# A prologue in another order: ones in two parts, tokens in 2 KB rows, chunks overlapped, maxima turned before the seam

**Trace summary.** One profiled execution on the slowest core, in us unless ns is written; L12 is line 12 of the kernel. 1 busy time (PEld: TensorE's weight loads), 2 busy tenths in 40 slices (PEclk: granted clock), 3 DMA queues, 4 the chain that ended last, 5 costly groups with the idle time before them and its releaser, 6 DMA issues. The chain is left out here.

```text
span 518.3 us, 14146 instructions; the slowest of 8 cores (513.4 to 518.3 us)
## 1 busy us (share of the span) xinstructions
PE 471.3 (91%) x5047; PEld 350.1 (68%) x5047; DVE 434.5 (84%) x905; ACT 435.7 (84%) x891; POOL 262.2 (51%) x244
## 2 busy tenths in 40 slices
PE   0698999999799999999989699999999999999974
PEld 0364444455478877888867578787878888887763
DVE  7697999994799899988969799989989998999652
ACT  2864888997789998999969989899999999988663
POOL 9007000004677754776635877556766766665500
PEclk9997999999999999999999999999999999999995
DMA  7447800000034421422630236313433232333210
GB/s 201 136 107 193 284 3 3 1 1 1 18 107 124 98 73 37 123 79 63 194 82 3 73 92 209 84 31 95 124 80 137 77 84 55 116 83 82 55 30 10
DMA packets 24148, 44.65 MB, mean 86 GB/s; under 512 B 4944, under 2 KB 8800, under 8 KB 23792
## 3 DMA queue, kind: packets, MB, share of 16 engines
q1 hardware_dynamic: 22880, 41.90, 29.0%
q0 software_dynamic: 480, 1.40, 0.9%
q10 hardware_dynamic: 720, 0.46, 0.4%
HBM read 19.23 MB, written 0.13 MB: 37 GB/s over the span
## 5 line engine op out<-in xcount | busy, mean ns | idle before, releaser
L1034 POOL TENSOR_TENSOR rotn<-rot,rnorm 128x512 f32<-128x512 f32 x82 | 85.0, 1047 | 44.6 <-ACT rnorm L1266 41.2
L1030 POOL TENSOR_TENSOR rot<-rot 128x512 f32<-128x512 f32 x40 | 51.2, 1279 | 62.5 <-DVE rot L1084 62.3
L716 ACT ACTIVATE prob<-ps_e 128x512 f32<-128x512 f32 x128 | 69.3, 596 | 7.2 <-PE ps_e L804 5.5
L642 DVE TENSOR_REDUCE part<-banks 128x2 f32<-128x1024 f32 x56 | 66.1, 1221 | 5.6 <-PE banks L761 5.2
L1286 ACT ACTIVATE kT<-turns,halves 128x512 f32<-128x512 f32 x84 | 53.5, 695 | 9.6 <-PE turns L1345 8.5
L1356 PE MATMUL banks<-w_hi,x_hi 128*128 128x512 f32 x120 | 56.4, 470 | 4.4 <-issue 3.8
L1084 DVE TENSOR_TENSOR rot<-banks,tab 128x256 f32<-128x256 f32 x156 | 57.9, 412 | 0.0
L1081 DVE TENSOR_TENSOR rot<-banks,tab 128x512 f32<-128x512 f32 x78 | 53.2, 682 | 4.1 <-POOL tab L1017 2.2
L1345 PE MATMUL turns<-ident,rotn 128*128 128x128 f32 x328 | 47.2, 276 | 7.6 <-POOL rotn L1034 5.6
L1023 POOL TENSOR_TENSOR rot<-rot 128x512 f32<-128x512 f32 x38 | 48.0, 1281 | 4.4 <-DVE rot L1084 4.4
L1356 PE MATMUL banks<-w_hi,x_lo 128*128 128x512 f32 x120 | 47.4, 395 | 0.0
(11 more groups left out here) (180 smaller groups left out, 1130.6 us busy)
## 6 DMA issues: line engine op xcount, KB each, us to landing
big<-big SPq DMA_DIRECT2D x120, 128.0 KB, 2.3
w_raw<-in_lqkv SPq DMA_DIRECT2D x18, 512.0 KB, 4.1
big<-big SPq DMA_DIRECT2D x80, 64.0 KB, 2.0
wo_sb<-in_lwo SPq DMA_DIRECT2D x6, 512.0 KB, 5.3
w_sb<-in_lw SPq DMA_DIRECT2D x6, 384.0 KB, 5.7
ks<-w_hi SPq DMA_DIRECT2D x6, 256.0 KB, 5.6
w_sb<-in_lw SPq DMA_DIRECT2D x6, 192.0 KB, 5.9
xin<-in_x_all SPq DMA_DIRECT2D x4, 256.0 KB, 6.5
```

The source lines that it names most:

```text
L642: dve.tensor_reduce(part[:, n % 2, i // CHUNK, :, i % CHUNK:i % CHUNK + 1], ps_s[:, u % SRING], AX.X, ALU.max).then_inc(v_max, 1)
L716: act.activation(prob[:, u % PSLOTS], ps_e[:, ESLOT["exp", u] % ERING], ACT.Exp, scale=GD ** -0.5).then_inc(a_exp, 1)
L1030: pool.tensor_tensor(rot[:, 1, HEADS[h]], rot[:, 1, HEADS[h]], rot2[:, 1, HEADS[h]], ALU.add).then_inc(g_addk[h], 1)
L1034: pool.tensor_tensor(rotn[:, part, HEADS[h]], rot[:, part, HEADS[h]], rnorm[:, part, HEADS[h]].unsqueeze(2).broadcast_to([P, PAIRS, HD]), ...
```

**Timings so far.**

| what | before |
|---|---|
| time, median of 3 runs | 522.58 us (521.44 to 525.02) |
| time of the profiled execution | 520.19 us |
| its span on the slowest core (core 2) | 518.3 us |
| spans of the 8 cores | 513.4 to 518.3 us |
| mean granted TensorE clock of the cores | 0.981 to 0.989 |
| TensorE matmul busy | 471.3 us (91%) |
| VectorE busy | 434.5 us (84%) |
| ScalarE busy | 435.7 us (84%) |
| GpSimd busy | 262.2 us (51%) |

**Reference program.**

```python
def reference(x, Wv, Wk, Wq, Wo, bo, ...):      # x: 1 x 2048 x 128, fp32
    xn = _layernorm(x, axis=-1)
    s = _L0_attn_ref(xn, Wv, Wk, Wq, Wo, bo)     # 16 heads of 8, softmax over all 2048 keys
    g = _silu(_L0_ffn_ref(xn, ...))              # 6 layers: local attention and feed-forward
    return x + s * g

def _layernorm(x, axis=-1, eps=1e-05):
    m = jnp.mean(x, axis=axis, keepdims=True)
    v = jnp.var(x, axis=axis, keepdims=True)
    return (x - m) / jnp.sqrt(v + eps)

def _L0_attn_ref(x, Wv, Wk, Wq, Wo, bo):
    ...
    energy = jnp.einsum('nqhd,nkhd->nqkh', queries, keys)
    attention = jax.nn.softmax(energy / np.sqrt(d), axis=2)
    out = jnp.einsum('nqkh,nkhd->nqhd', attention, values)
    return out.reshape(n, s, e) @ Wo + bo
```

**Patch.** The ones of `ks` are written for group 0 first and for groups 1 to 3 after the second chunk of keys. The tokens are read so that each partition takes four consecutive tokens (2 KB) instead of four tokens 128 apart; chunk 0, whose order matters, is put back in order in the copy behind its turn. The weights of the first layer and the parameters are requested once the last chunk of tokens is in. VectorE sums chunk i before it goes on with chunk i-1, and scales two of the four tiles of each chunk. The first two score units of duo 1 and the turn of duo 0's maxima move from the second block into the first. The counts of unread products change: 2 instead of 9 at the end of the units, 3 instead of 2 at the seam, now inside the first block.

```diff
--- before.py
+++ after.py
@@ -52,8 +52,9 @@
 FINISHED = (slice(0, 4), slice(4, 6), slice(6, 8))
 FIRST_HEADS = {1: (0, 0), 2: (0, 1), 3: (1, 0), 4: (1, 1)}
 FIRST_SQUARES = {7: (0, 0), 9: (0, 1), 11: (1, 0), 13: (1, 1)}
-IDLE_EACH, IDLE_LAST, IDLE_SEAM = 2, 9, 2
+IDLE_EACH, IDLE_LAST, IDLE_SEAM = 2, 2, 3
 LOW_PIECE = 256
+XN_ACT = 2
 VCOL = GD + 1
 MLOW = HROWS // 2
 
@@ -171,9 +172,9 @@
             part = between.enter_context(nc.sbuf_tensor("part", [P, 2, OWNT, 2, CHUNK], F32))
             nmax = between.enter_context(nc.sbuf_tensor("nmax", [P, 2, OWNT, 2], F32))
             mcols = between.enter_context(nc.sbuf_tensor("mcols", [P, 2, OWNT, 2, HROWS], F32R))
-            par, p_max = (between.enter_context(nc.semaphore(n)) for n in ("par", "p_max"))
+            par, p_max, p_maxt, a_max = (between.enter_context(nc.semaphore(n)) for n in ("par", "p_max", "p_maxt", "a_max"))
             maxima = [between.enter_context(nc.semaphore(n)) for n in ("v_max", "v_nmax", "v_mhi", "v_mcols")]
-            duo0 = (part, nmax, mcols, p_max, maxima)
+            duo0 = (part, nmax, mcols, p_max, p_maxt, a_max, maxima)
             first["banks"] = persistent.enter_context(nc.psum_tensor("banks", [P, SRING, 2, BANK], F32))
             stage_a(nc, x_all, wq, wk, wv, wo, bo, lqkv, eye, qmask, low_rows, ksplit, ks, k_chunk, k_in, qs, ident,
                     ident_r, XS, xres, vs, wout, bout, params, sources, keep_col, par, weights, first, duo0)
@@ -211,7 +212,7 @@
             ident_r, XS, xres, vs, wout, bout, params, sources, keep_col, par, weights, first, duo0):
 
 
-    part, nmax, mcols, p_max, maxima = duo0
+    part, nmax, mcols, p_max, p_maxt, a_max, maxima = duo0
     v_max = maxima[0]
     with ExitStack() as ctx:
         def sb(name, shape, dt=F32):
@@ -238,18 +239,19 @@
 
         x_in = [sem(f"x_in{j}") for j in range(CHUNKS)]
         w_in, eye_in, cst_in = (sem(n) for n in ("wA_in", "eye_in", "cst_in"))
-        v_sum, v_xc, a_sq, v_var, a_std, v_rstd, a_xn = (
-            sem(n) for n in ("v_sum", "v_xc", "a_sq", "v_var", "a_std", "v_rstd", "a_xn"))
-        p_xt, a_xt, p_q, a_qhi, v_qlo, p_k, a_khi, v_klo, p_v, a_v, g_const, xs_in, g_xs = (
+        v_sum, v_xc, a_sq, v_var, a_std, v_rstd, a_xn, v_xn = (
+            sem(n) for n in ("v_sum", "v_xc", "a_sq", "v_var", "a_std", "v_rstd", "a_xn", "v_xn"))
+        p_xt, a_xt, p_q, a_qhi, v_qlo, p_k, a_khi, v_klo, p_v, a_v, g_const, xs_in = (
             sem(n) for n in ("p_xt", "a_xt", "p_qA", "a_qhi", "v_qlo", "p_kA", "a_khi", "v_klo", "p_vA", "a_vA", "g_constA",
-                             "xs_in", "g_xs"))
+                             "xs_in"))
         block = ctx.enter_context(nc.Block())
         half = DIM // 2
 
         @block.sync
         def _(sp):
             for j in range(CHUNKS):
-                sp.dma_start(xin[:, j], x_all[j * BUF:(j + 1) * BUF].rearrange("(t p) d -> p t d", p=P)).then_inc(x_in[j], 16)
+                sp.dma_start(xin[:, j], x_all[j * BUF:(j + 1) * BUF].rearrange("(p t) d -> p t d", p=P)).then_inc(x_in[j], 16)
+            sp.wait_ge(x_in[CHUNKS - 1], 16)
             for share in range(SHARES):
                 cols = slice(share * INNER, (share + 1) * INNER)
                 sp.dma_start(weights["w_raw"][:, cols], lqkv[0, :, cols]).then_inc(weights["w_in"][share], 16)
@@ -260,28 +262,38 @@
             sp.wait_ge(a_xt, 1)
             sp.dma_start(XS[0:half, 0:BUF], XT[0:half, 0:BUF]).then_inc(xs_in, 16)
             sp.dma_start(XS[half:, 1:BUF + 1], XT[half:, 0:BUF]).then_inc(xs_in, 16)
-            sp.wait_ge(g_const, 4 * HGROUPS + 1)
+            sp.wait_ge(g_const, 4)
             for c in range(CHUNKS):
                 for piece in KEY_PARTS:
                     sp.wait_ge(*((a_khi, c + 1) if piece[1] == 0 else (v_klo, c + 1)))
                     move_keys(sp, 0, piece, ks, ksplit, k_chunk[c], slice(c * BANK, (c + 1) * BANK))
+            sp.wait_ge(g_const, 10)
             for piece in KEY_PARTS:
                 move_keys(sp, 1, piece, ks, ksplit, k_in[1])
 
         @block.gpsimd
         def _(pool):
             piece = SEQ // 4
-            for g in range(HGROUPS):
+
+            def ones(g):
                 for c in range(4):
                     pool.memset(ks[:, g, c * piece:(c + 1) * piece].bitcast(F32), 1.0).then_inc(g_const, 1)
+
+            ones(0)
             pool.memset(vs[:, :, :, GD:VCOL], 1.0).then_inc(g_const, 1)
+            pool.wait_ge(x_in[CHUNKS - 1], 16)
             for name, src in sources.items():
                 pool.dma_start(params[name][:], src).then_inc(par, 16)
-            pool.wait_ge(g_const, 4 * HGROUPS + 1)
+            pool.wait_ge(g_const, 5)
             pool.wait_ge(xs_in, 32)
             pool.wait_ge(cst_in, 64)
             pool.tensor_tensor(XS[half:, BUF - OWN:BUF - OWN + 1], XS[half:, BUF - OWN:BUF - OWN + 1],
-                               params["keepcol"][half:], ALU.mult).then_inc(g_xs, 1)
+                               params["keepcol"][half:], ALU.mult).then_inc(g_const, 1)
+            pool.wait_ge(g_const, 6)
+            pool.wait_ge(a_khi, 2)
+            for g in range(1, HGROUPS):
+                ones(g)
+            pool.wait_ge(g_const, 4 * HGROUPS + 2)
 
         @block.vector
         def _(dve):
@@ -307,24 +319,37 @@
                 dve.tensor_scalar(first["center"][:], ident[:], -1.0 / DIM, None, ALU.add).then_inc(v_const, 1)
                 dve.tensor_copy(first["ident_b"][:], ident[:]).then_inc(v_const, 1)
 
-            def centered(j):
+            def sums(j):
                 dve.wait_ge(x_in[j], 16)
                 dve.tensor_reduce(mean[:, j], xin[:, j], AX.X, ALU.add).then_inc(v_sum, 1)
+
+            def means(j):
                 dve.wait_ge(v_sum, 2 * j + 1)
                 dve.tensor_scalar(mean[:, j], mean[:, j], 1.0 / DIM, None, ALU.mult).then_inc(v_sum, 1)
+
+            def centered(j):
                 dve.wait_ge(v_sum, 2 * j + 2)
                 dve.tensor_tensor(xin[:, j], xin[:, j], mean[:, j].unsqueeze(2).broadcast_to(wide),
                                   ALU.subtract).then_inc(v_xc, 1)
 
-            def variance(j):
+            def square_sums(j):
                 dve.wait_ge(a_sq, j + 1)
                 dve.tensor_reduce(var[:, j], sq[:, j % 2], AX.X, ALU.add).then_inc(v_var, 1)
+
+            def variances(j):
                 dve.wait_ge(v_var, 2 * j + 1)
                 dve.tensor_scalar(var[:, j], var[:, j], 1.0 / DIM, EPS, ALU.mult, ALU.add).then_inc(v_var, 1)
 
             def inverse(j):
                 dve.wait_ge(a_std, j + 1)
                 dve.reciprocal(rstd[:, j], std[:, j]).then_inc(v_rstd, 1)
+
+            def normalized(j):
+
+                dve.wait_ge(v_rstd, j + 1)
+                for t in range(XN_ACT, BUFT):
+                    last = dve.tensor_scalar(xin[:, j, t], xin[:, j, t], rstd[:, j, t:t + 1], None, ALU.mult)
+                last.then_inc(v_xn, 1)
 
             def query_rows(b):
                 pair = slice(2 * b, 2 * b + 2)
@@ -355,10 +380,11 @@
 
             zeros()
             for i in range(CHUNKS + 1):
-                for stage, j in ((variance, i - 1), (centered, i), (inverse, i - 1)):
+                for stage, j in ((sums, i), (square_sums, i - 1), (means, i), (variances, i - 1), (centered, i),
+                                 (inverse, i - 1), (normalized, i - 1)):
                     if 0 <= j < CHUNKS:
                         stage(j)
-                    if i == CHUNKS and stage is variance:
+                    if i == CHUNKS and stage is variances:
                         low_keys(0)
                 if i == 0:
                     from_identity()
@@ -367,11 +393,11 @@
             reduce(0)
             low_keys(2)
             low_keys(3)
-            reduce(1)
-            query_rows(1)
-            for u in range(2, UNITS):
+            for u in range(1, UNITS):
                 reduce(u)
-                if u == UNITS // 2:
+                if u == 3:
+                    query_rows(1)
+                if u == 5:
                     split_first_x()
             dve.wait_ge(first["v_const"], 1)
             negated_maxima(dve, 0, part, nmax, mcols, maxima)
@@ -398,13 +424,17 @@
 
             def normalized(j):
                 act.wait_ge(v_rstd, j + 1)
-                for t in range(BUFT):
+                for t in range(XN_ACT):
                     last = act.activation(xin[:, j, t], xin[:, j, t], ACT.Copy, scale=rstd[:, j, t:t + 1])
                 last.then_inc(a_xn, 1)
 
             def save_turned(j):
                 act.wait_ge(p_xt, j + 1)
-                act.activation(XT[:, j * BANK:(j + 1) * BANK], keybank[j], ACT.Copy).then_inc(a_xt, 1)
+                if j == 0:
+                    act.activation(XT[:, 0:BANK].rearrange("f (p t) -> f t p", t=BUFT),
+                                   keybank[j].rearrange("f (t p) -> f t p", t=BUFT), ACT.Copy).then_inc(a_xt, 1)
+                else:
```

(57 more changed lines are left out.)

**After the run.** Run time went up by 1.2%.

| what | before | after |
|---|---|---|
| time, median of 4 runs | 522.01 us (520.11 to 525.02) | 528.65 us (527.99 to 529.89) |
| ratio to before | 1 | 1.0125, 95% interval 1.0072 to 1.0177 |
| spans of the 8 cores in the profiled run | 513.4 to 518.3 us | 517.1 to 525.9 us |
| mean granted TensorE clock of the cores | 0.981 to 0.989 | 0.964 to 0.983 |
| TensorE, VectorE, ScalarE busy on the slowest core | 471.3, 434.5, 435.7 us | 478.7, 431.0, 434.2 us |

What follows compares the result with a forecast made beforehand. One prologue chain, from tokens to the seam to the second block, was taken to set the time; gains of 3.8, 0.7, 0.6 and 1.3 us sum to 6.4 us, giving 516.2 us, range 512.8 to 520.0 us.

Steps and rivals of the forecast that it cites:

- mean product: First chunk's mean in the prologue: VectorE's product of four columns, no longer held by GpSimd's fills, gains 3.8 us.
- overlapped and freed work: Prologue: overlapping chunks and taking two of ScalarE's four scalings off gains about 0.7 us; less idle time between reductions, 0.6 us.
- what the prologue gives up should reach the end: One chain sets the prologue's time and later blocks wait for it, so its whole gain of 6.4 us reaches the kernel's end.
- less idle time: Between VectorE's eight reductions of maxima in the prologue, which stay 1.23 us each: gains 0.6 us.
- The seam: First to second block: turning and copying the maxima earlier hides part of the block's start and two scores, 1.3 us.
- The rival that the prediction named: Twelve late fills (5.6 us) hold VectorE's key and query work; about 5 us come back, 524 us; no chance of its own.
- The clock was left to the range: Clock dip at 45 to 55 us, some 3 us of TensorE's work: may vanish or grow, counted as nothing.
- its part of the forecast: Prologue ahead of the seam: 3.8 us from the mean, about 0.7 us from overlapping, 0.6 us from less idle time.

**Why the prediction was wrong.**

The prediction said 516.2 us (range 512.8 to 520.0 us), faster, from three gains: 3.8 us from a mean product no longer held up by GpSimd's fills, 1.3 us of overlapped and freed work ahead of the turns and maxima (0.7 and 0.6), and 1.3 us from turning the first maxima ahead of the seam between the blocks. The kernel took 528.65 us against 522.01 us.

**The main cause: the requests for the weights were put behind the tokens.** This is the step that failed: the prediction put this part of the diff at nothing, without a reason, and said that what the prologue gives up should reach the end. With nothing undone but the two waits for the last chunk of tokens, the kernel went from 1.0125 to 1.0034 times the kernel before, that is by 4.7 us of 521 us. What happens: 1.5 MB of weights are issued at 9.5 us on the slowest core instead of 2.9 us, its transfers are busy for 0.97 of the time and more from 12 to 20 us, and the first scores start 5.5 to 8.0 us after the keys of the first chunk are issued (at 15.5 to 16.9 us) instead of 3.6 to 3.8 us. TensorE waits 1.7 to 4.5 us for them. On the five cores that waited longest (2.8 to 4.5 us) its clock then fell to 0.50, and the way from the first scores to the maxima of the first duo took 15.8 to 17.9 us on them, 14.2 us on the other three. The two waits alone, put into the kernel before, cost it 0.45% (0.10 to 0.81%); on its two cores whose keys came last, behind the weights, the first scores followed after 3.6 us as before. That the cost is larger in the changed kernel fits its faster front, which carries the keys into the middle of the weights; the two costs, 0.9 and 0.45 points, lie no further apart than their spread, and the interaction was not measured by itself. The weights and the parameters were put off together; the kernel before requested its parameters from 8.5 us on as it is, so most of the cost should be the weights', but no run separates them.

**The second cause: a projection moved by two score units.** The prediction said that less idle time would lie between the reductions, 0.6 us. Instead the second half of the queries was projected so late that the last chunk's values waited 1.1 us for it, on every core. Even where the clock held, the way from the first scores to the maxima took 14.2 us instead of 13.5 us. On some cores (1 and 7 of the changed kernel, the two that ended last) the clock fell within two us of the pause, and it stayed at 0.50 for 13 us or more; at that level a score unit with its two unread products takes 1.87 us where VectorE's maximum takes 1.23 us. With the projection put back, and the requests at once, the 13.5 us were there again on all cores, no clock fell ahead of the seam, and the kernel went from 1.0034 to 0.9993, 2.1 us. The two intervals overlap slightly (1.0005 to 1.0062, and 0.9973 to 1.0014), and the kernels ran on different chips. The exact share that the pause itself has, against the order of the work behind it, wasn't measured separately.

**The mean product: right in kind, wrong in reach.** The 3.8 us were to come from a product of four columns on VectorE that GpSimd's fills held up. It took 0.17 us on all eight cores after the change. But the 3.95 us were the slowest core's. In the kernel before it took 3.05 and 3.95 us on cores 0 and 2, 0.17 to 1.03 us on the other six, though the fills ran over it on all of them. The Trainium skill, "Trainium Architecture — The Big Picture", section "What this means for kernel authors", says that VectorE and GpSimd share one pair of ports into the on-chip memory, taken as an exclusive lock; that the product ran in 0.17 us within the fills on core 6 and in 3.95 us on core 2 is in keeping with a lock that is sometimes free, but nothing here shows the port itself. With only the new front put into the kernel before (fills in two parts, 2 KB rows, overlapped chunks) the first move of keys was issued 5.4 and 4.4 us earlier on cores 0 and 2, and 1.4 to 3.0 us earlier on the other six. A term read from the slowest core is worth only as much as the next core behind it allows.

**The seam: a loss where 1.3 us of gain were forecast.** Turning and copying the maxima ahead of the seam was to hide part of the second block's start and two score units. The first exponential was forecast to come sooner than 4.1 us after the last step of the maxima; where the clock held it came 5.1 to 5.5 us after it. Its first scores did start earlier, 3.7 us after the maxima of duo 0 instead of 4.15 us. But the two score units, the turn and the fillers now stand ahead of the second block, and with it ahead of VectorE's first maximum of duo 1: that starts 3.9 us after the maxima of duo 0 instead of 1.8 us, and the rest of the first exponential's scores stands behind it. From the maxima of duo 0 to those of duo 1 it took 14.7 us at best after the change and 12.8 to 13.85 us before. With requests and queries set right, it took 14.6 to 15.4 us with the new seam and 12.7 to 13.8 us with the old one. In the time of the whole kernel that hardly shows: 0.9993 and 0.9987, with the spans of all cores and runs at 515.5 and 514.2 us in the mean. With the late requests the new seam had 1.0125 and the old one 1.0072, and these intervals overlap.

**The rival that the prediction named did not come.** It feared that the twelve fills that were put off would hold VectorE's work on the keys and query rows, for a time of 524 us. They ran from 23.31 to 28.96 us on the slowest core, and the low halves of the keys within them took 0.68 us, as before; no query rows were made within them on that core.

**The clock was left to the range.** The prediction saw the clock fall at the seam of the kernel before and counted nothing for it. It did not ask where else in the new order TensorE pauses. The Trainium skill, "TensorE: Matmul & The Clock Gate", section "What's actually happening", says that the throttled state is the default and activity releases it. The trace agrees as far as this: on the slowest core after the change TensorE was busy for 0.66 us between 20 and 24 us, and the clock was at 0.50 behind it. Activity did not bring it back at once, though: on the same core it stayed at 0.50 from 34 to 47 us, with TensorE busy for 4.00 of 4 us from 36 to 44 us.

**The front did not reach the end either.** The whole front taken alone, with all the rest as in the kernel before, moved the time by -0.13% with an interval of -0.40% to +0.15%, so that even its part of the forecast, some 5 us, did not reach the end. In its one profiled run the maxima of duo 2 came 2.7 us earlier in the mean of the cores; why the time does not follow stays open.

**What to carry to other kernels.**

A request that is put off does not disappear: look at what the queues carry when it is served, and above all whether the short transfers that the next stage waits for fall into it. When the front of a kernel gets faster, its small transfers move too, and may land among large ones that were over before. Work that is moved ahead of a seam between blocks also moves the start of every engine's next block: ask which engine has its next useful work behind that seam. And every pause of TensorE in a stage that leans on fillers has to be priced at the lower clock, at which the fillers themselves can set the pace; here the slowest cores were ones that met it.

**What the runs showed of the hardware.**

- With only the two waits taken out of the changed kernel, a pause of 1.1 us of TensorE, with work on both sides, was followed within two us by a fall of the clock to 0.50 on two of eight cores and not on the other six, with the same program. On core 4 the fall lasted over 20 us although TensorE was busy for 4.00 of 4 us in four of the six stretches from 32 to 56 us.
- A move of 64 KB between on-chip tensors landed after 2.0 to 2.1 us (median) in the kernel before, and after 3.1 to 4.4 us behind the late weights in the changed one; a copy of 128 KB took 7.5 us instead of 2.6 us.
- The granted clock had two levels only, 0.50 and 1.00, in the 1 us stretches from 16 to 64 us; values between them stand only in stretches in which it changed.
- Cores of one chip that ran the same changed program differed by 8.8 us in the profiled execution, and which core was slowest changed from run to run.
